# Local attention in two layers: the query norm moves from the row maximum to the exponential, and four pieces of order change

## The chip, the cores and the metric

One core of one Trainium2 chip runs the whole program. The metric is the device time of one execution in microseconds (us). The kernel before takes 2551.91 us, the median of 3 runs (2548.9 to 2557.62). All numbers of the profile come from one profiled execution on that core.

## The reference

The program computes four parts in a row on 8 sequences of 512 tokens and 256 features: an attention with decay, a feed-forward of 8 experts with a router, a causal attention with 16 heads, and at last two layers of local attention with a gated feed-forward. Only the last part is touched by the change. Cut to what matters, one of its two layers is:

```python
h = shift_token(x)
q, k, v = split(h @ wqkv)                       # 8 heads of 64
q = q / norm(q) * qs;  k = k / norm(k) * ksc    # norm over the 64 entries of a head
q, k = rotary_xpos(q, k)
sim = 8 * einsum(q, k)                          # a block of 128 rows sees itself and the block before it
sim = where(mask, -huge, sim)
o = einsum(softmax(sim), v)
x = x + o @ wo
h = layernorm(shift_token(x)) * lg + lb
a, g = split(h @ w1 + b1)
x = x + (a * gelu(g)) @ w2 + b2
```

## The kernel before, in words

The last part is `phase_layers`. A **half** is one sequence in one layer, so there are 16 halves, n = 0 to 15. The core works on the attention of half n and on the feed-forward of half n-1 at the same time. Five engines each have an instruction order written out by hand, and semaphores tie the orders together. TensorE is the engine with the most work, and its order interleaves the two halves.

**Rotation of half n** (`rotations`, one copy of the function for each engine). Tiles t = 0 to 3 are blocks of 128 tokens. For each tile TensorE's `project(n, t)` makes q, k and v in three banks (`l_free`). ScalarE squares q and k (`square(n, t, 0)` and `square(n, t, 1)`, L1949) and copies v (L1954). VectorE multiplies by the rotary tables (`turn`, L1711 and twice L1713), sums the squares (`norms`, L1721), ScalarE takes the root (`square_root`, L1961), VectorE the reciprocal (`invert`, L1727) into `inv`. GpSimd adds the two rotary products (`add(n, t, 0)` for q, `add(n, t, 1)` for k, L1591) and multiplies the keys by their inverse norm (`scale_keys`, L1529). TensorE then transposes q and k (`flip_qk(n, t)`, L2155: four transposes for q, four for k). The q part waits for `added`, the k part for `k_rotated`, which is what `scale_keys` posts. TensorE's order is `project(n, 1)`, `flip_hn(n-1)` (L2250), `flip_qk(n, 0)`, `project(n, 2)`, `flip_qk(n, 1)`, `project(n, 3)`. A call `between` inside the rotation belongs to the other half: on ScalarE it is `high_rows` (L2035 twice, L2039 twice), on VectorE `low_rows` (L1830 twice).

**Attention of half n** has eight steps j = 0 to 7 (four blocks for each of two groups of four heads), run from slots p = 0 to 8. `scores(n, j)` (L2181) fills two score banks, each with two heads. VectorE's `row_max` reads each head with one custom instruction (L1768). It adds the mask, multiplies by the negative inverse norm of the query, writes the product to `probs` and the minimum to `nmax`. ScalarE's `exps` (L1991) computes exp(nmax - x) and the row sum. VectorE inverts the sums (`invert_sums`, L1773), GpSimd scales the rows (`scale_probs`, L1618, four instructions a step), TensorE transposes (`flip`, L2202), VectorE and ScalarE copy half each out (`pT_out`, L1751 and L2003), TensorE multiplies by v (`output`, L2221), and after every second step ScalarE copies the output bank out (`oT_out`, L2009). In slot p TensorE issues, in this order, one or two blocks of `hidden` (the first feed-forward product of half n-1), `flip(n, p-2)`, `scores(n, p)` and `output(n, p-3)`. `scores(n, p)` waits until the row maxima of step p-1 have read the banks. `output(n, 2)`, `output(n, 4)` and `output(n, 6)` wait for `oT_out` 0, 1 and 2.

**Feed-forward of half n-1.** VectorE and ScalarE copy the hidden blocks out (`take_out`, L1779 and L2016). After the slots ScalarE loads the table of Gelu (L2073) and runs `gelu` (L2023), VectorE multiplies (L1787), and TensorE's `contract` uses the result. The table of Exp is loaded at L1982, that of the root at L2096.

## Time and profile before

| | |
|---|---|
| time of the profiled execution | 2551.91 us |
| its span, first to last instruction | 2550.2 us |
| TensorE busy | 2277.8 us (89%) |
| VectorE busy | 1543.9 us (61%) |
| ScalarE busy | 1313.8 us (52%) |
| GpSimd busy | 923.9 us (36%) |
| mean granted TensorE clock | 0.940 |

Engines are named PE (TensorE matmul), PEld (its weight load), DVE (VectorE), ACT (ScalarE), POOL (GpSimd) in the rows. Times are from the start of the span. An instruction's row has its start, its duration, the engine, the line of the kernel, the operation with output and inputs, and in brackets how long the engine stood idle before it and what released it. A matmul's end is modelled, and consecutive matmuls overlap. The phase of the change runs from about 1209 us to the end.

### The profile page before, as it was taken

The page shows a single profiled execution, that of the slowest core. Times are in us where ns is not written, and L with a number is a line of the kernel's source. Part 1 is how long each engine was busy: PE and PEld are TensorE (multiplying, and loading weights), DVE is VectorE, ACT ScalarE, POOL GpSimd, SP SyncE. Part 2 cuts the span into 40 slices and gives each one's busy share as a digit, 9 for nine tenths or more (in the row PEclk, how much of TensorE's full clock was granted, in tenths as well). Part 3 has the DMA queues.
Part 4 walks back from the last instruction along what each step waited for, and adds up shares of the span by engine and source line. Part 5 has one row for each costly group of instructions (what it writes and reads, how often), then busy time and mean ns, then how long its engine had stood idle before and what let it go on. Part 6 is the DMA issues. An engine that isn't in the chain of part 4 may idle for free.

```text
span 2550.2 us, 45048 instructions
## 1 busy us (share of the span) xinstructions
PE 2277.8 (89%) x15746; PEld 1730.5 (68%) x15746; DVE 1543.9 (61%) x4777; ACT 1313.8 (52%) x3211; POOL 923.9 (36%) x1363
## 2 busy tenths in 40 slices
PE   7999599996787888876699999999999999999997
PEld 4666499995444363543577777777777777777776
DVE  5555422224666658564567767776777676776764
ACT  1222133333555656554556675666755576556762
POOL 2221122213434443322543344333544445434451
PEclk9999699998787889878799999999999999999998
DMA  3222311112001020001200000000101000000000
GB/s 131 99 99 83 131 38 38 37 31 79 19 25 44 3 67 3 34 2 42 89 9 18 10 10 18 17 18 10 44 26 62 26 6 22 26 26 26 1 18 25
DMA packets 75936, 96.39 MB, mean 38 GB/s; under 512 B 6113, under 2 KB 69090, under 8 KB 75458
## 3 DMA queue, kind: packets, MB, share of 16 engines
q1 hardware_dynamic: 70786, 81.89, 9.5%
q0 software_dynamic: 3408, 9.31, 1.3%
q8 instruction: 130, 2.13, 0.3%
q10 hardware_dynamic: 1520, 2.31, 0.2%
q14 instruction: 92, 0.75, 0.1%
HBM read 62.69 MB, written 30.28 MB: 36 GB/s over the span
## 4 chain that ended last, share of the span: by engine, by line
PE 27%; DVE 9%; ACT 8%; issue 5%; POOL 3%; DMA 0%; SPq 0%; DVEq 0%; POOLq 0%; ACTq 0%
PE l_free L2106 4%; PE l_free L2108 3%; PE l_free L2107 3%; PE l_out L2221 3%; PE l_score L2181 3%; POOL l_probs L1618 2%; PE l_turned L2202 2%; DVE l_work L1787 2%; DVE l_probsT L1713 2%; DVE l_u_low L1793 1%; PE l_turned L2106 1%; PE l_turned L2107 1%; PE l_turned L2108 1%; ACT l_probs L1991 1%; PE l_turned L2155 1%
## 5 line engine op out<-in xcount | busy, mean ns | idle before, releaser
L1618 POOL TENSOR_SCALAR l_probs<-l_probs,l_rinv 128x256 f32<-128x256 f32 (+1 forms) x512 | 223.6, 458 | 228.7 <-DVE l_rinv L1773 228.6
L1051 DVE CUSTOM_DVE_ANT_0 c_raw<-cbank,c_later 128x256 f32<-128x256 f32 (+3 forms) x512 | 218.7, 487 | 73.6 <-PE cbank L1238 72.7
L1991 ACT ACTIVATE l_probs<-l_probs,l_nmax 128x256 f32<-128x256 f32 (+1 forms) x512 | 239.9, 473 | 26.1 <-DVE l_nmax L1768 26.1
L1154 ACT ACTIVATE c_cprobsT<-cbank 128x384 f32<-128x384 f32 (+1 forms) x384 | 180.9, 524 | 90.2 <-PE cbank L1264 90.1
L1768 DVE CUSTOM_DVE_ANT_0 l_probs<-l_score,mask,l_inv 128x256 f32<-128x256 f32 (+1 forms) x512 | 200.1, 447 | 28.8 <-PE l_score L2181 28.2
L2106 PE MATMUL l_free<-l_part,l_w_high 128*128 128x512 f32 x384 | 165.9, 432 | 9.6 <-DVE l_probsT L1713 6.6
L2106 PE MATMUL l_free<-l_wqkv_high,l_yT 128*128 128x512 f32 x384 | 159.4, 415 | 8.0 <-DVE l_wqkv_low L1835 7.7
L1751 DVE COPY l_probsT<-l_turned 128x512 f32<-128x512 f32 (+1 forms) x128 | 79.9, 624 | 131.9 <-PE l_turned L2202 80.9
L953 POOL TENSOR_SCALAR_AFFINE_SELECT c_cprobsT<-c_cprobsT 128x256 f32<-128x256 f32 x256 | 99.5, 412 | 160.2 <-ACT c_cprobsT L1154 158.0
L2107 PE MATMUL l_free<-l_wqkv_low,l_yT 128*128 128x512 f32 x384 | 152.7, 398 | 0.0
L2107 PE MATMUL l_free<-l_yT,l_w_high 128*128 128x512 f32 x384 | 152.4, 397 | 0.0
L2108 PE MATMUL l_free<-l_wqkv_high,l_part 128*128 128x512 f32 x384 | 152.4, 397 | 0.0
L2108 PE MATMUL l_free<-l_part,l_w_low 128*128 128x512 f32 x384 | 152.3, 397 | 0.0
L718 PE MATMUL h_bank<-m_xsT,m_w1s 128*128 128x128 f32 x1248 | 148.5, 278 | 0.4 <-issue 0.4
L718 PEld LDWEIGHTS h_bank<-m_xsT,m_w1s 128*128 128x128 f32 x1248 | 145.2, 195 | 0.8 <-issue 0.7
L2181 PE MATMUL l_score<-l_kT,l_flipped 64*128 64x256 f32 (+1 forms) x1024 | 130.4, 373 | 13.0 <-DVE l_nmax L1768 13.0
L643 POOL DMA_INDIRECT m_xs<-xn_d,source x39 | 64.4, 1652 | 214.0 <-PE xT_bank L706 181.6
L727 PE MATMUL y_bank<-w,m_hT 128*128 x624 | 141.0, 379 | 0.0
L2221 PE MATMUL l_out<-l_probsT,l_v 128*64 128x128 f32 x1792 | 128.1, 283 | 12.6 <-ACT l_oT L2009 12.6
L1264 PE MATMUL cbank<-c_cqT,c_ckT 64*128 64x256 f32 (+2 forms) x512 | 97.4, 413 | 46.5 <-ACT c_cprobsT L1154 39.3
L662 DVE TENSOR_TENSOR m_y<-y_bank,b 128x256 f32<-128x256 f32 x39 | 16.6, 425 | 200.4 <-PE y_bank L727 200.4
L693 ACT ACTIVATE m_hT<-h_bank,m_b1s 128x128 f32<-128x128 f32 x312 | 89.2, 368 | 85.0 <-PE h_bank L718 71.6
(260 smaller groups left out, 5833.5 us busy)
## 6 DMA issues: line engine op xcount, KB each, us to landing
w<-in_W1T SPq DMA_DIRECT2D x8, 1024.0 KB, 8.1
w<-in_W2T SPq DMA_DIRECT2D x8, 1024.0 KB, 11.3
l_came<-y_d SPq DMA_DIRECT2D x16, 512.0 KB, 3.8
ys_d<-m_y SPq DMA_DIRECT2D x39, 128.0 KB, 1.7
xn_d<-a_prods SPq DMA_DIRECT2D x8, 512.0 KB, 3.5
c_came<-x_d SPq DMA_DIRECT2D x8, 512.0 KB, 4.9
y_d<-c_raw SPq DMA_DIRECT2D x8, 512.0 KB, 3.7
y_d<-l_y SPq DMA_DIRECT2D x8, 512.0 KB, 2.9
```

The costliest lines, as they stand in the source:

```text
L718: last = pe.matmul(h_bank[2 * (j % 2) + h][:, f, :], w1s[j % 2][:, c, (4 * h + f) * P:(4 * h + f + 1) * P], xsT[:, j % 2, c, :], start=c = ...
L727: last = pe.matmul(y_bank[j % 2][:, 0:D], hT[:, j % 2, f, :], w, start=f == 0, stop=f == FC - 1)
L1051: last = dve.tensor_tensor_reduce(raw[:, CHUNKS - NS + s, h * 2 * P:h * 2 * P + wide], score_place("scores", u, s)[:, h * 2 * P:h * 2 * P ...
L1154: act.activation(probsT[s][:, c % 2, i, k0:k0 + w], turned_place(j, s)[:, 0:w], ACT.Exp).then_inc(probs_ready[s], 1)
L1618: pool.tensor_scalar(a, a, rinv[:, j, r, h:h + 1], 1.0, ALU.mult, ALU.mult).then_inc(normed, 1)
L1768: dve.tensor_tensor_reduce(probs[:, j % 2, r, h, 0:width], score_bank[r][:, 2 * P * h:2 * P * h + width], ban, inv[s][:, w, head:head + 1] ...
L1991: act.activation(a, a, ACT.Exp, bias=nmax[:, j, r, h:h + 1], scale=-1.0, accum_out=rsum[:, j % 2, r, h:h + 1])\
L2106: pe.matmul(out, a[0], b[0], start=start, stop=False)
L2107: pe.matmul(out, a[0], b[1], start=False, stop=False)
L2108: return pe.matmul(out, a[1], b[0], start=False, stop=stop)
L2181: last = pe.matmul(score_bank[half][:, 2 * P * h:2 * P * h + width * P], qT[s][r, p, w * P:(w + 1) * P], kT[s][r, p, k0 * P:(k0 + width) * ...
L2221: last = pe.matmul(out_bank[DH2 * half:DH2 * (half + 1), at:at + P], v[s][:, k0 + k, head:head + DH2], probsT[:, j % 2, half, 2 * h + k, : ...
```

## The change

Five things change, all in `phase_layers`.

1. `row_max` no longer multiplies by the query's inverse norm. The custom instruction gets the constant 1.0 and takes the maximum, so `probs` and `nmax` hold raw scores. A new `scaled_bias(r)` makes the bias of bank r, -nmax * inv, for its two heads in one small instruction (128x2). It is issued for bank 0 after the third of a step's four maxima, for bank 1 after the fourth, and it posts the new semaphore `bias_ready`.
2. `exps` reads the inverse norm as its per-row scale, in place of the constant -1.0, and waits for `bias_ready` of its bank, no longer for its own head's maximum.
3. The negation of `inv` at the end of VectorE's rotation (L1741) goes.
4. In `rotations` on ScalarE, VectorE and GpSimd the q part of tile t now comes before the root, reciprocal or key scaling of tile t-1, and `between` moves from tile 2 to tile 1.
5. In ScalarE's slots `oT_out` moves behind `exps` and `pT_out`, and the Gelu table is loaded in slot 8, between the last `exps` and `pT_out(n, 6)`, no longer after `oT_out(n, 2)`.

```diff
                 def rotations(n):                      # GpSimd
                     for t in range(1, NT + 1):
+                        if t < NT:
+                            add(n, t, 0)
                         if t >= 2:
                             scale_keys(n, t - 1)
                         if t < NT:
-                            add(n, t, 0)
                             add(n, t, 1)
...
                 def rotations(n, between):             # VectorE
-                    s, pair, _, _ = place(n)
                     for t in range(1, NT + 1):
+                        if t < NT:
+                            turn(n, t, 0)
                         if t >= 2:
                             invert(n, t - 1)
                         if t < NT:
-                            turn(n, t, 0)
                             turn(n, t, 1)
                             norms(n, t)
-                        if t == 2:
+                        if t == 1:
                             between()
-                    dve.wait_ge(inv_ready[s], pair * NT + NT)
-                    chain.step(dve.tensor_scalar(inv[s][:, :, 0:H2], inv[s][:, :, 0:H2], -1.0, None, ALU.mult))
...
-                    cp, w = step_of(j)
+                    def scaled_bias(r):
+                        dve.wait_ge(nmax_ready, 4 * J + 2 * r + 2)
+                        cp, w = step_of(j)
+                        unit = inv[s][:, w, 4 * cp:4 * cp + 4].rearrange("p (h r) -> p r h", r=2)
+                        dve.scalar_tensor_tensor(nmax[:, j, r, :], nmax[:, j, r, :], -1.0, unit[:, r, :], ALU.mult, ALU.mult).then_inc(bias_ready, 1)
+
                     for r in range(2):
                         dve.wait_ge(scores_ready, 2 * J + r + 1)
                         for h in range(2):
-                            head = 4 * cp + 2 * h + r
-                            dve.tensor_tensor_reduce(probs[:, j % 2, r, h, 0:width], score_bank[r][:, 2 * P * h:2 * P * h + width], ban,
-                                                     inv[s][:, w, head:head + 1], 3e38, ALU.add, ALU.min, nmax[:, j, r, h:h + 1]).then_inc(nmax_ready, 1)
+                            dve.tensor_tensor_reduce(probs[:, j % 2, r, h, 0:width], score_bank[r][:, 2 * P * h:2 * P * h + width], ban, 1.0, -3e38,
+                                                     ALU.add, ALU.max, nmax[:, j, r, h:h + 1]).then_inc(nmax_ready, 1)
+                            if r and h == 0:
+                                scaled_bias(0)
+                    scaled_bias(1)
...
                 def rotations(n, between):             # ScalarE
                     for t in range(1, NT + 1):
+                        if t < NT:
+                            square(n, t, 0)
                         if t >= 2:
                             square_root(n, t - 1)
                         if t < NT:
-                            square(n, t, 0)
                             square(n, t, 1)
                             v_out(n, t)
-                        if t == 2:
+                        if t == 1:
                             between()
...
                     for r in range(2):
+                        act.wait_ge(bias_ready, 2 * J + r + 1)
                         for h in range(2):
-                            act.wait_ge(nmax_ready, 4 * J + 2 * r + h + 1)
+                            head = 4 * cp + 2 * h + r
                             a = probs[:, j % 2, r, h, 0:width]
-                            act.activation(a, a, ACT.Exp, bias=nmax[:, j, r, h:h + 1], scale=-1.0, accum_out=rsum[:, j % 2, r, h:h + 1])\
-                               .then_inc(probs_ready, 1)
+                            act.activation(a, a, ACT.Exp, bias=nmax[:, j, r, h:h + 1], scale=inv[s][:, w, head:head + 1],
+                                           accum_out=rsum[:, j % 2, r, h:h + 1]).then_inc(probs_ready, 1)
...
                         if att:
+                            if 0 < p <= STEPS:
+                                exps(n, p - 1)
+                            if ffn and p == 8:
+                                act.preload_act_table(ACT.Gelu)
+                            if 0 <= p - FLIP_LAG < STEPS:
+                                pT_out(n, p - FLIP_LAG)
                             if p in (5, 7):
                                 oT_out(n, (p - 5) // 2)
-                            if 0 < p <= STEPS:
-                                exps(n, p - 1)
-                            if 0 <= p - FLIP_LAG < STEPS:
-                                pT_out(n, p - FLIP_LAG)
...
-                    if att and ffn:
-                        act.preload_act_table(ACT.Gelu)
```

GpSimd's order in the rotation of a half, before. L1591 is `add` and L1529 `scale_keys`. The first two rows are tile 0; the tiles after it lie in `l_work`, `l_y` and `l_work` (tiles 1, 2, 3).

```order
L1591 TENSOR_TENSOR l_probs<-l_probs,l_probsT 128x512 x2
L1529 TENSOR_TENSOR l_probs<-l_probs,l_inv 128x512
L1675 TENSOR_TENSOR l_rstd<-l_ve,minus_half 128x4
L1591 TENSOR_TENSOR l_work<-l_work,l_probsT 128x512 x2
L1529 TENSOR_TENSOR l_work<-l_work,l_inv 128x512
L1591 TENSOR_TENSOR l_y<-l_y,l_probsT 128x512 x2
L1529 TENSOR_TENSOR l_y<-l_y,l_inv 128x512
```

The same stretch in the changed kernel:

```order
L1591 TENSOR_TENSOR l_probs<-l_probs,l_probsT 128x512 x2
L1529 TENSOR_TENSOR l_probs<-l_probs,l_inv 128x512
L1676 TENSOR_TENSOR l_rstd<-l_ve,minus_half 128x4
L1591 TENSOR_TENSOR l_work<-l_work,l_probsT 128x512 x2
L1591 TENSOR_TENSOR l_y<-l_y,l_probsT 128x512
L1529 TENSOR_TENSOR l_work<-l_work,l_inv 128x512
L1591 TENSOR_TENSOR l_y<-l_y,l_probsT 128x512
L1591 TENSOR_TENSOR l_work<-l_work,l_probsT 128x512
L1529 TENSOR_TENSOR l_y<-l_y,l_inv 128x512
```

The key scaling of tile 1 now stands behind the q addition of tile 2, and that of tile 2 behind the q addition of tile 3.

ScalarE's order at the end of the slots, from step 6's exponentials on, before. L1991 is `exps`, L2003 `pT_out`, L2016 `take_out`, L2009 `oT_out`, L2023 `gelu`.

```order
L2009 ACTIVATE l_oT<-l_out 128x2x2x128
L1991 ACTIVATE l_probs,l_rsum<-l_probs,l_nmax 128x256 x4
L2003 ACTIVATE l_probsT<-l_turned 128x8x64
L2016 ACTIVATE l_flipped<-l_free 128x512
L1991 ACTIVATE l_probs,l_rsum<-l_probs,l_nmax 128x256 x4
L2003 ACTIVATE l_probsT<-l_turned 128x8x64
L2009 ACTIVATE l_oT<-l_out 128x2x2x128
L2073 ACT_TABLE_LOAD
L2023 ACTIVATE l_flipped<-l_flipped,l_b 128x512 x2
```

The same stretch in the changed kernel (L2001 is now `exps`, L2013 `pT_out`, L2019 `oT_out`, L2026 `take_out`, L2033 `gelu`):

```order
L2001 ACTIVATE l_probs,l_rsum<-l_probs,l_nmax,l_inv 128x256 x4
L2013 ACTIVATE l_probsT<-l_turned 128x8x64
L2019 ACTIVATE l_oT<-l_out 128x2x2x128
L2026 ACTIVATE l_flipped<-l_free 128x512
L2001 ACTIVATE l_probs,l_rsum<-l_probs,l_nmax,l_inv 128x256 x4
L2068 ACT_TABLE_LOAD
L2013 ACTIVATE l_probsT<-l_turned 128x8x64
L2019 ACTIVATE l_oT<-l_out 128x2x2x128
L2033 ACTIVATE l_flipped<-l_flipped,l_b 128x512 x2
```

The first output copy has moved behind step 6's exponentials, and the table load has moved ahead of the last two copies.

## Rows read from the trace of the kernel before

**Rows 1.** Stretches: us, busy us of each engine (instructions), granted clock, DMA share, GB/s.
```profile
1255.00:1260.00 5.00, 2.46 (x24) 2.12 (x24) 2.60 (x11) 3.18 (x12) 2.28 (x5) 0.57 0.02 3
1700.00:1800.00 100.00, 97.66 (x710) 79.16 (x709) 71.51 (x207) 60.48 (x146) 40.45 (x56) 1.00 0.05 17
```
**Rows 2.** Waits of PE from 1300 to 2500 us: total us, times, longest.
```profile
PE l_out L2221 <- ACT l_oT L2009: 11.8, 15, 0.8
PE l_score L2181 <- DVE l_nmax L1768: 10.5, 15, 0.8
PE l_free L2106 <- DVE l_probsT L1713: 6.6, 15, 0.5
```
**Rows 3.** PE in time, the rotation of one half.
```profile
1714.42 1.03 PE L2155 MATMUL l_turned<-ident,l_work 128*128 128x128 f32 x8
1720.77 0.50 PE L2106 MATMUL l_free<-l_part,l_w_high 128*128 128x512 f32 x1 [0.38 <-DVE l_probsT L1713]
1725.40 1.13 PE L2181 MATMUL l_score<-l_kT,l_flipped 64*128 64x256 f32 x8 [0.69 <-DVE l_nmax L1768]
```
**Rows 4.** The other engines in time, the same rotation.
```profile
1708.59 0.60 ACT L1954 ACTIVATE l_v<-l_free 128x512 f32<-128x512 f32 x1 [0.83 <-PE l_free L2108]
1711.82 0.60 ACT L1949 ACTIVATE l_probs<-l_free 128x512 f32<-128x512 f32 x1 [0.73 <-PE l_free L2108]
1715.11 1.45 ACT L2035 ACTIVATE l_hT<-l_score,l_lng 128x512 f32<-128x512 f32 x2
1717.48 0.60 ACT L1931 ACTIVATE l_flipped<-l_turned 128x512 f32<-128x512 f32 x1
...
1711.52 1.05 POOL L1529 TENSOR_TENSOR l_work<-l_work,l_inv 128x512 f32<-128x512 f32 x1 [0.91 <-DVE l_inv L1727]
1713.99 2.66 POOL L1591 TENSOR_TENSOR l_y<-l_y,l_probsT 128x512 f32<-128x512 f32 x2 [1.42 <-DVE l_probsT L1713]
```
**Rows 5.** Groups by form: count, busy us, mean ns, idle before.
```profile
L1768 DVE CUSTOM_DVE_ANT_0 l_probs<-l_score,mask,l_inv 128x256 f32<-128x256 f32 x384 | 163.2, 481 | 28.2 <-PE l_score L2181 28.2
L1051 DVE CUSTOM_DVE_ANT_0 c_raw<-cbank,c_later 128x256 f32<-128x256 f32 x128 | 46.5, 420 | 0.0
L2035 ACT ACTIVATE l_hT<-l_score,l_lng 128x512 f32<-128x512 f32 x32 | 23.1, 780 | 14.0 <-PE l_score L2250 14.0
L2023 ACT ACTIVATE l_flipped<-l_flipped,l_b 128x512 f32<-128x512 f32 x96 | 67.1, 715 | 0.3
```
**Rows 6.** The end of the slots of the same half, in time.
```profile
1753.77 0.48 DVE L1768 CUSTOM_DVE_ANT_0 l_probs<-l_score,mask,l_inv 128x256 f32<-128x256 f32 x1 [0.25 <-PE l_score L2181]
1754.18 0.48 DVE L1768 CUSTOM_DVE_ANT_0 l_probs<-l_score,mask,l_inv 128x256 f32<-128x256 f32 x1
...
1754.30 0.51 ACT L1991 ACTIVATE l_probs<-l_probs,l_nmax 128x256 f32<-128x256 f32 x1 [0.24 <-DVE l_nmax L1768]
1756.19 0.19 ACT L1991 ACTIVATION_READ_ACCUMULATOR l_probs<-l_probs,l_nmax 128x1 f32 x1
1757.54 0.60 ACT L2009 ACTIVATE l_oT<-l_out 128x512 f32<-128x512 f32 x1 [0.43 <-PE l_out L2221]
1758.15 1.28 ACT L2073 ACT_TABLE_LOAD   x1
1759.44 1.34 ACT L2023 ACTIVATE l_flipped<-l_flipped,l_b 128x512 f32<-128x512 f32 x2
...
1758.28 1.09 PE L2221 MATMUL l_out<-l_probsT,l_v 128*64 128x128 f32 x16 [0.79 <-ACT l_oT L2009]
```
**Rows 7.** Steps 1 and 2, in time: the inverse of the sums, its reader, the transposes.
```profile
1737.71 0.17 DVE L1773 RECIPROCAL l_rinv<-l_rsum 128x4 f32<-128x4 f32 x1
1737.97 1.86 POOL L1618 TENSOR_SCALAR l_probs<-l_probs,l_rinv 128x256 f32<-128x256 f32 x4 [1.08 <-DVE l_rinv L1773]
1740.09 0.71 PE L2202 MATMUL l_turned<-ident,l_probs 64*128 64x64 f32 x16
```
**Rows 8.** Half 0, PE in time.
```profile
1248.87 2.06 PE L2181 MATMUL l_score<-l_kT,l_flipped 64*128 64x256 f32 x8 [2.48 <-DVE l_nmax L1768]
```

6 lines of the change are left out of this document (4 added, 2 removed).

## The prediction, as it was put on record before the changed kernel ran

> **What bounds the kernel now.** I read the granted clock and busy time by stretches first. In a typical 100 us of the phase TensorE is busy 97.66 us at clock 1.00, and no other engine passes 72 us [rows 1]. So the phase lasts as long as TensorE's work plus its idle time, and only what adds to or takes from that idle time can move the result. Then I read who TensorE waits for. From 1300 to 2500 us, where all 15 halves with both kinds of work lie, three waits come once per half: 0.38 us before the first hidden block for VectorE's last rotary products (6.6 us in all), 0.69 us before `scores(n, 1)` for the row maxima of step 0 (10.5 us), and 0.79 us before `output(n, 6)` for `oT_out` 2 (11.8 us) [rows 2, 3, 6]. Last I read one half in time on all engines, since everything below depends on how much room lies between a producer and TensorE's next need for it. The numbers are of the half at 1704 to 1784 us. The halves alike in work show the same waits with nearly the same lengths [rows 2].
>
> **Rotation, what goes.** The reordering lets `square` and `turn` of tile 3's q start without waiting for root, reciprocal and `low_rows` of tile 2. The 0.38 us wait should go. The 0.69 us wait is behind norms, reciprocal and the negation of tile 3, all of which move forward with `turn(3, 1)`, and the negation is gone, so that one should go too. As idle time this is 1.07 us a half. In a run without a wait TensorE starts the next matmul about 0.24 us before the modelled end of the one before, so each wait costs a little more than its idle time. Bounds are 1.07 and 1.55; I take 1.3 us.
>
> **Rotation, what comes.** `flip_qk(n, 1)` starts at 1714.42, and its k part some 0.4 us later, at 1714.82 [rows 3]. It needs `scale_keys(n, 1)`. Before, that ran at 1711.52 for 1.05 us, so it was 2.2 us early [rows 4]. Now it stands behind `add(n, 2, 0)`, which needs `turn(n, 2, 0)`, which needs `square(n, 2, 0)`, which needs the q product of tile 2. That product is issued by TensorE only two products (k and v of tile 2) ahead of the transposes. From the start of that square to the start of the addition the trace has 1713.99 - 1711.82 = 2.17 us. One addition is half of 2.66 us, 1.33, and the scaling 1.05 [rows 4]. So the keys are ready at 1711.82 + 2.17 + 1.33 + 1.05 = 1716.37, and TensorE stands 1.55 us where it did not stand before. This does not depend on a guess of any new duration.
>
> It gets worse by `between`. On ScalarE `high_rows` now comes before the query and key copies of tile 0 and so before `square(n, 2, 0)`. The v copy of tile 1 starts at 1708.59 and leaves ScalarE free for the next at about 1709.1, `high_rows` takes 1717.48 - 1715.11 = 2.37 us, and the two copies after it about 0.96 us (they are of the size of the 0.60 us copies and overlap) [rows 4]. That puts the square at about 1712.4 and not 1711.82, 0.6 us later, and the keys at 1716.97. The new stall is 1.55 to 2.15 us; I take 2.15, as the order leaves nothing to fill it. The rest of the rotation then runs 2.15 us later on TensorE, which is also why the two old waits vanish surely. Net: 2.15 - 1.3 = +0.85 us a half (bounds 0 and +1.1).
>
> **The slots, one step.** The custom instruction of the row maximum loses its per-row scalar. The nearest row of the same instruction with a constant takes 420 ns against 481 at 128x256 [rows 5], so each gets 0.06 us shorter, and its spacing falls from 0.41 (1753.77 to 1754.18) to 0.35 us [rows 6]. The bias instruction is not in the trace. The nearest row is the reciprocal on 128x4: 0.17 us, with its reader starting 0.26 us after its own start [rows 7]. VectorE's work in a step therefore stays about equal: four times 0.06 saved, two times 0.1 to 0.2 added. The latency does not. Before, the first exponential starts 1754.30 - 1753.77 = 0.53 us after the first maximum [rows 6]. Now it starts after three maxima and the bias, 3 x 0.35 + 0.26 = 1.31 us. That is +0.78 us.
>
> Each exponential now reads two per-row operands, bias and scale. A group on ScalarE with two takes 780 ns at 128x512, one with a bias alone 715 [rows 5], so +0.065 us each, and 0.26 us for the four of a step (bounds 0 and 0.5). The Trainium skill (ScalarE: Activation LUTs, section What ACT_TABLE_LOAD costs) has 93 ns for each per-partition pointer operand. By that the four would cost 0.37 us, and the forecast would be 0.1 us a step later; the two groups here differ in source and function, so they don't decide between the two.
>
> So the row sums of a step come 1.0 us later. What hangs on them is thin. In step 2 GpSimd starts at 1737.97 and runs 1.86 us, so the rows are ready at 1739.83, and the transposes start at 1740.09, 0.26 us later [rows 7]. VectorE's inverse of the sums at 1737.71 was queued behind its half of `pT_out(n, 1)`, so only about 0.65 of the 1.0 us reach it. The first stall is then 0.65 - 0.26 = 0.4 us. After that VectorE's and ScalarE's loop (maxima 1.3, exponentials 2.24, inverse 0.1) is some 3.7 us, just under TensorE's 3.8 us a step, so it should not add up. The two output copies that are now behind the exponentials (slots 5 and 7) free the output bank some 0.4 us too late for `output(n, 2)` and `output(n, 4)`. But they also let the exponentials of these slots start at once. Together the slots may cost 0 to 1.3 us a half; I take 0.5, the first stall and little of the rest.
>
> **The end of the slots.** Before, the last exponentials end at 1756.38, `oT_out` 2 starts at 1757.54, and `output(n, 6)` 0.74 us later at 1758.28 [rows 6]. Now the exponentials end 1.0 us later, at 1757.4, the Gelu table takes 1.28 us, to 1758.7 [rows 6], then `pT_out(n, 6)` about 0.5 us, then `oT_out` 2, and 0.74 us on `output(n, 6)`: 1759.9. That is +1.6 us a half. The lower bound, with the exponentials on time, is 1756.38 + 1.28 + 0.5 + 0.74 = 1758.9, +0.6 us. Nothing is won for it: Gelu starts no earlier than before, and its reader `contract` did not wait for it in these halves [rows 2]. What is queued behind on ScalarE (Gelu, the next half's rows) is later by the same amount as TensorE, so it costs nothing more.
>
> **Sum.** +0.85 + 0.5 + 1.6 = +2.95 us for each of 15 halves, +44 us. Half 0 has no feed-forward to fill TensorE. There the wait before `scores(n, 1)` was 2.48 us [rows 8], which covers most of the new stall, and later steps are a chain of the engines where 1.0 us of latency shows now and then; I take +2 us (0 to 5). The sum is 2551.91 + 46 = 2598 us. The profiled execution, on which the sum is made, is the median run itself.
>
> **Rivals.**
> *A cheap version of the same.* The steps absorb everything, and the exponentials of the last step are hardly later: rotation 0.3, slots 0, end 0.7, so 15 us, 2567 to 2580. For it: TensorE's delay in the rotation gives the other engines room that I may have counted too low. Against it: the chains are short and each link is a row. Chance 0.15.
> *The clock.* After a wait of 2.48 us in half 0 eight score matmuls took 2.06 us, against 1.13 in a full half [rows 3, 8], and a stretch with TensorE half idle was granted 0.57, a mixture of the levels 1.2 and 2.4 GHz [rows 1]. If each new stall drops the clock for 3 us of work, each half pays 3 us more: +45, about 2643. Against it: one stall of 2.15 us between long busy stretches is less idle than there. Chance 0.08.
> *The table.* A mechanism of this kernel could make the load longer than 1.28 us when it stands right behind an exponential rather than a copy, by the time that the engine takes to empty. Here copy, load and Gelu follow at 1757.54, 1758.15 and 1759.44, with no gap [rows 6]. If 1.4 us came on top, that would be +21 us, 2619. Chance 0.05. The Trainium skill (ScalarE: Activation LUTs, section What ACT_TABLE_LOAD costs) counts such a drain of about 1.38 us with every load; the trace shows none that the row of the load does not already hold.
> *Faster.* TensorE never stands before the k part of `flip_qk(n, 1)`. That needs the keys before 1714.82, 1.55 us earlier than even the short chain gives, so GpSimd's order would have to matter less than it does. It turns to a gain where stall plus end cost less than the 1.3 us a half that the two old waits return. With no stall and an end cost of 0.3 it is -15 us, 2537. The price of the stall is built from rows that repeat in 15 halves, so I give this 0.05.
> *No change.* The five effects cancel within 0.3% (about 8 us, what a measurement of this kernel can tell from no change), 0.04.
>
> **How the numbers follow.** Forecast 0.63 with an own range of 2580 to 2618, cheap version 0.15, clock 0.08, table 0.05, faster 0.05, no change 0.04. The range for 8 times in 10 is 2570 to 2622. It leaves out the clock, the faster case, no change and the edge of the cheap version. Slower by over 0.3% is 0.91, within 0.04, faster 0.05.
>
> **What would show it.** In the profile after, a wait of TensorE's L2155 on GpSimd's key scaling (L1529), about 1.5 to 2.2 us, 16 times, is the first step. The waits of 10.5 and 6.6 us gone from the list are the second. The wait of `output` on `oT_out` grown from 0.79 to about 2.4 us at `output(n, 6)` is the third, with `output(n, 2)` and `output(n, 4)` joining it. The first exponential of a step 1.3 us after the first maximum is the fourth. The granted clock at 1.00 in full halves rules out the clock. I am wrong if L2155 has no wait, or if the exponentials of step 7 end no later than before.

## The result, and the profile after

The changed kernel takes 2635.16 us (median of 4 runs, 2627.0 to 2642.0), against 2550.4 us for the kernel before (4 runs, 2548.75 to 2557.62). The ratio is 1.0325, with a 95% interval of 1.0286 to 1.0365: slower by about 84 us, where +46 was forecast. The profiled execution of the changed kernel has a span of 2631.7 us.

First the place of the time, by stretches. The columns are: stretch, its length, busy us of PE, PEld, DVE, ACT and POOL (with instructions), granted TensorE clock, DMA share, GB/s. The first row of each is half 0 up to the first `flip_hn`, the second the 15 halves behind it up to the last `flip_hn`. The kernel before:

```profile
1209.00:1309.00 100.00, 71.39 (x481) 55.70 (x481) 52.19 (x165) 46.51 (x120) 46.08 (x52) 0.80 0.18 67
1309.00:2506.00 1197.00, 1156.10 (x8779) 924.24 (x8780) 854.45 (x2534) 757.07 (x1902) 518.67 (x770) 1.00 0.06 20
```

The changed kernel, the same two pieces of work:

```profile
1209.00:1316.00 107.00, 76.52 (x480) 58.96 (x480) 60.67 (x178) 49.13 (x119) 45.94 (x52) 0.73 0.18 62
1316.00:2586.00 1270.00, 1169.41 (x8781) 933.75 (x8781) 894.48 (x2761) 798.71 (x1902) 514.95 (x770) 0.99 0.06 19
```

The 15 halves are 73 us longer. TensorE's idle time in them (length less busy) goes from 40.9 to 100.6 us, +59.7 or 4.0 a half, and its busy time for the same matmuls grows by 13.3 us. Half 0 is 7 us longer, of which only 1.9 is idle time and 5.1 is the same matmuls at a lower clock, 0.73 for 0.80. So about three quarters of the loss is waiting and one quarter is the clock.

Who TensorE waits for, in the changed kernel from 1300 to 2580 us (the 15 halves). Columns: the waiting line, the one waited for, us in all, times, longest.

```profile
PE l_out L2231 <- ACT l_oT L2019: 44.7, 45, 3.5
PE l_turned L2165 <- POOL l_work L1529: 30.0, 15, 2.5
PE l_turned L2212 <- POOL l_probs L1619: 14.8, 30, 0.8
PE l_score L2191 <- DVE l_nmax L1771: 4.5, 9, 0.6
```

Against [rows 2]: the wait of the hidden block for `l_probsT` (6.6 us) is gone. The wait of `scores` for the maxima fell only from 10.5 to 4.5 us. The wait of `output` (L2231) on `oT_out` grew from 11.8 us at 15 places to 44.7 at 45. Two new ones stand beside it: the k part of `flip_qk` (L2165) on the key scaling, and a second wait per half of the transposes (L2212) on the scaled probabilities.

One half of the changed kernel in time, PE's rows with a wait alone (start, length, line, in brackets the idle time before it and its releaser):

```profile
1749.26 0.66 PE L2165 MATMUL l_turned<-ident,l_work 128*128 128x128 f32 x4 [1.92 <-POOL l_work L1529]
...
1771.10 0.71 PE L2212 MATMUL l_turned<-ident,l_probs 64*128 64x64 f32 x16 [0.16 <-POOL l_probs L1619]
1775.74 0.71 PE L2212 MATMUL l_turned<-ident,l_probs 64*128 64x64 f32 x16 [0.83 <-POOL l_probs L1619]
1781.56 1.09 PE L2231 MATMUL l_out<-l_probsT,l_v 128*64 128x128 f32 x16 [0.35 <-ACT l_oT L2019]
1790.51 0.66 PE L2231 MATMUL l_out<-l_probsT,l_v 128*64 128x128 f32 x8 [0.78 <-ACT l_oT L2019]
1796.15 1.09 PE L2231 MATMUL l_out<-l_probsT,l_v 128*64 128x128 f32 x16 [1.70 <-ACT l_oT L2019]
```

The last three are outputs 2, 4 and 6. The brackets add up to 5.74 us; the kernel before had 0.38 + 0.69 + 0.79 and a first transposes' wait of 0.18 us, 2.04 in all.

**The stall in the rotation.** The other engines ahead of 1749.26, ScalarE (`high_rows` of the forward pass L2045 and L2049, query and key copies L1937 and L1943, `square(n, 2, 0)` L1955), VectorE (`turn`, L1712) and GpSimd (addition L1591, key scaling L1529):

```profile
1741.41 1.45 ACT L2045 ACTIVATE l_hT<-l_score,l_lng 128x512 f32<-128x512 f32 x2
...
1744.75 0.61 ACT L1955 ACTIVATE l_probs<-l_free 128x512 f32<-128x512 f32 x1
...
1745.49 0.69 DVE L1712 TENSOR_TENSOR l_y<-l_free,l_scaled 128x512 f32<-128x512 f32 x1 [0.79 <-ACT l_probs L1955]
...
1746.92 1.28 POOL L1591 TENSOR_TENSOR l_y<-l_y,l_probsT 128x512 f32<-128x512 f32 x1 [3.99 <-DVE l_probsT L1714]
1748.16 1.05 POOL L1529 TENSOR_TENSOR l_work<-l_work,l_inv 128x512 f32<-128x512 f32 x1
```

From square to addition it is 2.17 us, exactly the figure of the prediction, then 1.24 and 1.05 us, and the transposes start 0.05 us after the end of the scaling. The chain is the one that was forecast, and TensorE stands 1.92 us here and 2.0 as the mean of 15.

**The end of the slots.** The rows of the same half that answer to [rows 6], ScalarE:

```profile
1792.93 0.59 ACT L2001 ACTIVATE l_probs<-l_probs,l_nmax,l_inv 128x256 f32<-128x256 f32 x1
...
1793.62 1.28 ACT L2068 ACT_TABLE_LOAD   x1
1794.92 0.60 ACT L2013 ACTIVATE l_probsT<-l_turned 128x512 f32<-128x512 f32 x1
1795.41 0.59 ACT L2019 ACTIVATE l_oT<-l_out 128x512 f32<-128x512 f32 x1
```

Last exponential, table, `pT_out`, `oT_out` follow without a gap, and output 6 starts 0.74 us behind `oT_out`. The load right behind an exponential takes 1.28 us and the next instruction starts 1.30 us after the load's start, so the rival of the table (1.4 us on top) has no place here.

**The exponentials, the maxima and the bias instruction**, groups by form (count, busy us, mean ns of one, idle before):

```profile
L2001 ACT ACTIVATE l_probs<-l_probs,l_nmax,l_inv 128x256 f32<-128x256 f32 x384 | 226.0, 591 | 82.7 <-DVE l_nmax L1766 82.6
L1771 DVE CUSTOM_DVE_ANT_0 l_probs<-l_score,mask 128x256 f32<-128x256 f32 x384 | 146.5, 419 | 22.4 <-PE l_score L2191 22.4
L1766 DVE SCALAR_TENSOR_TENSOR l_nmax<-l_nmax,l_inv 128x2 f32<-128x2 f32 x256 | 72.9, 285 | 4.4
```

The same group of exponentials in the kernel before:

```profile
L1991 ACT ACTIVATE l_probs<-l_probs,l_nmax 128x256 f32<-128x256 f32 x384 | 190.3, 499 | 26.1 <-DVE l_nmax L1768 26.1
```

The maximum takes 419 ns, where 420 was forecast. The exponential grew by 92 ns, where 65 was taken. The bias instruction takes 171 ns in the median, where 170 was taken, but 285 in the mean. The mean comes from instructions like these, VectorE (the rows of L1766; the two of L1771 are the first maxima of steps 2 and 3):

```profile
1758.82 0.67 DVE L1766 SCALAR_TENSOR_TENSOR l_nmax<-l_nmax,l_inv 128x2 f32<-128x2 f32 x1
...
1769.47 0.42 DVE L1771 CUSTOM_DVE_ANT_0 l_probs<-l_score,mask 128x256 f32<-128x256 f32 x1 [0.46 <-PE l_score L2191]
...
1770.51 0.45 DVE L1766 SCALAR_TENSOR_TENSOR l_nmax<-l_nmax,l_inv 128x2 f32<-128x2 f32 x1
...
1773.59 0.42 DVE L1771 CUSTOM_DVE_ANT_0 l_probs<-l_score,mask 128x256 f32<-128x256 f32 x1
...
2046.67 3.50 DVE L1766 SCALAR_TENSOR_TENSOR l_nmax<-l_nmax,l_inv 128x2 f32<-128x2 f32 x1
```

And GpSimd at the same times:

```profile
1758.43 1.05 POOL L1529 TENSOR_TENSOR l_work<-l_work,l_inv 128x512 f32<-128x512 f32 x1 [0.72 <-DVE l_inv L1728]
...
1769.11 1.85 POOL L1619 TENSOR_SCALAR l_probs<-l_probs,l_rinv 128x256 f32<-128x256 f32 x4 [4.56 <-DVE l_rinv L1779]
...
2046.70 3.45 POOL L1643 TENSOR_TENSOR l_w_low<-l_w_raw,l_w_high 128x1536 fp32r<-128x1536 f32 x1
```

An instruction on two numbers per row takes 0.67, 0.45 or 3.50 us and ends where GpSimd's ends, at 1759.49 beside 1759.48, at 1770.96 beside 1770.96 and at 2050.17 beside 2050.15. The first delays the fourth maximum of step 0, for which `scores(n, 1)` waits. In the second case the first exponential of step 2 starts 1.52 us behind the first maximum; in step 3, where the same instruction takes 0.16 us, it is 1.23 us. From the first maximum of step 2 to that of step 3 it is 4.12 us, above TensorE's 3.8. The third holds up the exponentials of the other two heads of a step, and TensorE waits 3.48 us for `oT_out` at 2052.59, the longest wait of the list. It is not a matter of these three: 84 of the 256 bias instructions take over 0.22 us, and every one of them ends within 0.03 us of the end of a GpSimd instruction. This agrees with the Trainium skill (SBUF — State Buffer, section Who interferes with whom): a VectorE instruction whose two inputs both lie in SBUF contends with a GpSimd instruction that reads SBUF, and the port pair that the two engines share is an exclusive lock.

**The clock.** Stretches of the changed kernel right behind the stall at 1749.26 (columns as above; the eighth figure, ahead of the last two, is the granted clock):

```profile
1752.00:1754.00 2.00, 2.00 (x6) 1.53 (x5) 1.35 (x4) 0.65 (x2) 0.00 (x0) 0.51 0.00 0
1754.00:1756.00 2.00, 2.00 (x13) 1.39 (x14) 1.16 (x4) 0.88 (x2) 1.92 (x2) 1.00 0.00 0
```

TensorE is busy in both, with 6 matmuls at 0.51 (the 1.2 GHz level) and 13 at 1.00 (2.4 GHz). Such a low stretch follows the stall in 8 of the 15 halves, and one more stands behind a wait of 1.78 us at output 6. The kernel before has two in its 15 halves, behind waits of 3.82 and 1.96 us elsewhere (L2234), and none in the rotation.

### The profile page after: what moved, and what is told of

It reads as the page before. It is cut to its first block, busy times and chain, and to the rows that moved or that the text cites. A ratio compares the mean times of both kernels' runs of the same rounds, so it can differ in the third digit from the quotient of the medians.

```text
span 2631.7 us, 45273 instructions
## 1 busy us (share of the span) xinstructions
PE 2300.4 (87%) x15746; PEld 1744.6 (66%) x15746; DVE 1592.2 (60%) x5017; ACT 1357.9 (52%) x3211; POOL 920.2 (35%) x1363
## 4 chain that ended last, share of the span: by engine, by line
PE 34%; ACT 8%; DVE 7%; issue 2%; POOL 2%; DMA 0%; SPq 0%; DVEq 0%; ACTq 0%
PE l_free L2116 5%; PE l_free L2117 5%; PE l_free L2118 5%; PE l_score L2244 4%; PE l_out L2231 3%; ACT l_probs L2001 3%; PE l_score L2191 3%; PE l_turned L2212 2%; PE l_turned L2116 2%; PE l_turned L2118 2%; PE l_turned L2117 2%; DVE l_probs L1771 2%; POOL l_probs L1619 1%; PE l_turned L2165 1%; DVE l_probsT L1714 1%
## 5 line engine op out<-in xcount | busy, mean ns | idle before, releaser
L2001 ACT ACTIVATE l_probs<-l_probs,l_nmax,l_inv 128x256 f32<-128x256 f32 (+1 forms) x512 | 287.6, 565 | 90.4 <-DVE l_nmax L1766 90.3
L1771 DVE CUSTOM_DVE_ANT_0 l_probs<-l_score,mask 128x256 f32<-128x256 f32 (+1 forms) x512 | 177.9, 385 | 22.4 <-PE l_score L2191 22.4
L2231 PE MATMUL l_out<-l_probsT,l_v 128*64 128x128 f32 x1792 | 132.1, 288 | 48.9 <-ACT l_oT L2019 48.9
L2231 PEld LDWEIGHTS l_out<-l_probsT,l_v 128*64 128x64 f32 x1792 | 101.3, 141 | 84.3 <-ACT l_probsT L2013 69.1
```

The source lines that it names most:

```text
L1771: dve.tensor_tensor_reduce(probs[:, j % 2, r, h, 0:width], score_bank[r][:, 2 * P * h:2 * P * h + width], ban, 1.0, -3e38, ALU.add, ALU.ma ...
L2001: act.activation(a, a, ACT.Exp, bias=nmax[:, j, r, h:h + 1], scale=inv[s][:, w, head:head + 1], accum_out=rsum[:, j % 2, r, h:h + 1]).then ...
L2231: last = pe.matmul(out_bank[DH2 * half:DH2 * (half + 1), at:at + P], v[s][:, k0 + k, head:head + DH2], probsT[:, j % 2, half, 2 * h + k, : ...
```

## The experiments

In all of them the kernel before ran on the same chip, with medians of 2553.3 us (2548.58 to 2559.69), 2553.98 (2546.43 to 2556.99) and 2556.15 us (2548.45 to 2561.2) in the three groups of runs. A time "against before" below is the difference to the median of its own group. The groups are the first four, the next four and the last two kernels.

**e1_math: the kernel before with the new formula alone** (maximum without the per-row scalar, bias instruction, per-row scale of the exponentials; order and slots as before).

```diff
+                            if r and h == 0:
+                                scaled_bias(0)
+                    scaled_bias(1)
...
+                            a = probs[:, j % 2, r, h, 0:width]
+                            act.activation(a, a, ACT.Exp, bias=nmax[:, j, r, h:h + 1], scale=inv[s][:, w, head:head + 1],
```

> The kernel before with the row maximum, bias and exponential changed (points 1 to 3 of the change) and all orders as before. Theory (the parts are separate delays of TensorE that nearly add): the first exponential of a step comes 0.7 to 1.0 us later and each takes 0.09 us longer, so the transposes of steps 1 and 2 wait about 1.0 us a half in place of 0.2, output 6 waits about 0.5 us more, and the wait for the row maxima of step 0 shrinks by 0.3; +1.2 us a half and +4 in half 0, about +22 us over before. Rival (the parts only hurt together, because one late step makes the next late): under +8 us alone.

Measured: 2577.36 us, +24 (ratio 1.0098, 1.0074 to 1.0123). TensorE's waits from 1300 to 2500 us:

```profile
PE l_out L2228 <- ACT l_oT L2016: 17.0, 14, 1.3
PE l_turned L2209 <- POOL l_probs L1618: 16.1, 31, 1.3
...
```

The two waits of the rotation stand as before (10.4 and 6.6 us). The later row sums alone bring the second transposes' wait (31 instead of some 15) and take the wait at output 6 to 1.25 us a half.

**e2_rotation: the kernel before with the new order of the rotation alone**, on all three engines, with `between` at tile 1.

```diff
+                        if t < NT:
+                            square(n, t, 0)
                         if t >= 2:
                             square_root(n, t - 1)
                         if t < NT:
-                            square(n, t, 0)
                             square(n, t, 1)
                             v_out(n, t)
-                        if t == 2:
+                        if t == 1:
                             between()
```

(`turn`, with `invert`, on VectorE and `add`, with `scale_keys`, on GpSimd in the same way.)

> The kernel before with the orders of the rotation changed on GpSimd, VectorE and ScalarE (point 4) and nothing else. Theory: TensorE waits 2.0 us before the k part of the transposes of tile 1, the wait of 0.38 us goes, that for the row maxima of step 0 stays at about 0.5, so +1.4 us a half, and in over half of the halves the clock falls to its lower level after the 2 us wait, as in the changed kernel (9 of 15), which costs about 1 us each time: +21 for waits, +9 for the clock, +1 in half 0, about +31 us. Rival (the fall of the clock needs the other waits of the changed kernel too): no fall in any full half, about +22 us.

Measured: 2590.52 us, +37 (ratio 1.0137, 1.0108 to 1.0166). The waits:

```profile
PE l_turned L2158 <- POOL l_work L1529: 29.9, 15, 2.5
...
PE l_score L2184 <- DVE l_nmax L1770: 2.5, 5, 0.6
```

The stall is the same 2.0 us a half. The waits grow by 29.9 and lose 6.6 + 8.0 of the two old ones, +15 us. The rest is the clock: from 1209 us to the end TensorE is busy 1280.85 us for the same 9408 matmuls that took 1255.76 before, +25 us, and a low stretch stands behind the stall in 14 of 15 halves, more often than in the whole change. The profiled execution is the slowest of the four (2598.22 us), and 5.7 us of what it takes more lie ahead of the phase, outside the change. The wait for the maxima stays in five halves, though this kernel has no bias instruction.

**e3_slots: the kernel before with the new order of ScalarE's slots alone** (output copies behind the exponentials, Gelu table ahead of the last two copies).

```diff
+                            if ffn and p == 8:
+                                act.preload_act_table(ACT.Gelu)
                             if 0 <= p - FLIP_LAG < STEPS:
                                 pT_out(n, p - FLIP_LAG)
+                            if p in (5, 7):
+                                oT_out(n, (p - 5) // 2)
```

> The kernel before with ScalarE's slots changed (point 5: output copies behind the exponentials, Gelu table before the last copies) and nothing else. Theory: output 2 and output 4 wait about 0.4 us each, output 6 about 0.6 us more than its 0.79; +1.4 us a half, about +20 us. Rival (without the later exponentials the output copies are still in time, and only the table costs): +0.6 us a half, about +9 us.

Measured: 2561.05 us over 10 runs, +8 (ratio 1.0024, 1.0011 to 1.0036). The wait list has

```profile
PE l_out L2221 <- ACT l_oT L2009: 25.8, 45, 1.4
```

against 11.8 and 15 times in [rows 2]. The waits at outputs 2 and 4 are there (0.35 us each), as the theory wanted and its rival did not. The one at output 6 is 1.0 instead of 0.79 us, where +0.6 was expected. The waits grew by 14 us, less than the theory's 21, and the time by 8, the rival's number; the other 6 us stand in TensorE's busy time, 1250.18 us for the 9408 matmuls against 1255.76. This trace has no low stretch in the 15 halves, where the kernel before has two, which may be a part of it; the rest is open.

**e4_pool_back: the changed kernel with GpSimd's order as before** (`scale_keys` ahead of `add(n, t, 0)`).

```diff
-                        if t < NT:
-                            add(n, t, 0)
                         if t >= 2:
                             scale_keys(n, t - 1)
                         if t < NT:
+                            add(n, t, 0)
                             add(n, t, 1)
```

> The changed kernel with GpSimd's rotation order set back (key scaling of tile t-1 ahead of the q addition of tile t). Theory (the order on GpSimd makes the stall of the transposes): the key scaling then waits only for the inverse norm, which VectorE makes right after the first three products of tile 2's q, so the wait of 2.0 us becomes 0.8 to 0.9 and the clock does not fall: -1.2 us a half and -9 for the clock, about -26 us against the changed kernel, near 2608. Rival (the stall is made by ScalarE, whose LayerNorm rows now come before the square of tile 2, and VectorE's inverse behind it): the wait stays above 1.7 us and the time within 8 us of the changed kernel's.

Measured: 2601.92 us (ratio to before 1.0196, 1.017 to 1.0221), 33 us less than the changed kernel. The waits:

```profile
PE l_turned L2164 <- POOL l_work L1529: 14.9, 15, 1.5
...
PE l_score L2190 <- DVE l_nmax L1770: 0.8, 1, 0.8
```

The stall is halved, to 1.0 us a half, and no stretch at the lower clock follows it. The other 1.0 us stays: on VectorE the reciprocal of tile 1 still stands behind the q products of tile 2. The wait for the maxima is gone in all halves but one. With GpSimd's old order the last step of `norms` of tile 3 takes 0.17 us in 14 halves; in the fifteenth it takes 1.03 us, and that half has the wait of 0.83. The first bias instruction of step 0 is now ahead of the key scaling and takes 0.16 us instead of 0.67; the second takes 0.82 us beside it, but the fourth maximum is already done.

**e5_between_back: e2_rotation with `between` left at tile 2.**

```diff
-                        if t == 1:
+                        if t == 2:
                             between()
```

> e2_rotation with the other half's LayerNorm rows (`between`) set back from tile 1 to tile 2 on ScalarE and VectorE. Theory: the chain of the k part starts 0.6 us earlier, so the wait of 2.0 us before it becomes 1.4 to 1.5, which is still below what makes the clock fall in most halves; the wait before the first hidden block may come back at 0.3. About -0.4 us a half and most of the clock's 15 us back: near 2575. Rival (the two other engines' rows do not matter for the k part): the wait stays at 2.0 and the time within 8 us of e2_rotation's 2590.

Measured: 2570.29 us, +16 (ratio 1.0067, 1.0051 to 1.0084). The waits:

```profile
PE l_turned L2158 <- POOL l_work L1529: 20.1, 15, 1.4
...
PE l_score L2184 <- DVE l_nmax L1770: 8.3, 15, 0.7
```

The stall is 1.34 us a half, 0.65 less than with `between` at tile 1, which is the 0.6 us that the prediction had counted for `high_rows`. No low stretch stands behind it, and the 9408 matmuls take 1260.14 us. The medians of this kernel and of e2_rotation are 20 us apart, their profiled spans 28. In the profiled executions e2_rotation has 9.8 us more stall, 5.8 less wait for the maxima, and 20.7 more busy time: there the last 0.65 us of the stall cost more by the clock than by themselves.

**e6_pointer: the kernel before, the exponentials' scale of -1.0 read from a column in memory** instead of a constant. Nothing else is changed, and the values are the same.

```diff
-                            act.activation(a, a, ACT.Exp, bias=nmax[:, j, r, h:h + 1], scale=-1.0, ...
+                            act.activation(a, a, ACT.Exp, bias=nmax[:, j, r, h:h + 1], scale=minus_one[:], ...
```

> The kernel before, but the exponential reads its scale of -1 from a column in memory, one value per row, in place of the constant. Theory: each exponential takes 92 ns longer (591 in place of 499 at 128x256, as in the changed kernel), 0.37 us a step; it eats the room of 0.26 us before the transposes, so +0.2 to +0.5 us a half, +3 to +8 us. Rival (the longer exponentials of the changed kernel come from the bias or the new data, not from the second operand): 499 ns as before and no change in time.

Measured: 2554.86 us over 10 runs (ratio 1.0005, 0.9993 to 1.0017): no difference in time, where 3 to 8 us were expected. The group:

```profile
L1993 ACT ACTIVATE l_probs<-l_probs,l_nmax,l_minus_one 128x256 f32<-128x256 f32 x384 | 225.8, 592 | 16.0 <-DVE l_nmax L1769 15.9
```

592 ns against 499: the per-row scale costs 93 ns by itself, in the same function and shape. That is the figure of the Trainium skill (ScalarE: Activation LUTs, section What ACT_TABLE_LOAD costs) for a per-partition pointer operand, and not the 65 ns that I drew from two groups of other shapes. By itself it hides wholly; 0.37 us a step is within the room that the slots before had.

**e7_gpsimd_light: the changed kernel, GpSimd's scaling of the probabilities cut to 8 columns.** It leaves out the rest of the normalisation. One run.

```diff
-                            a = probs[:, j % 2, r, h, 0:width]
+                            a = probs[:, j % 2, r, h, 0:8]
```

> The changed kernel with GpSimd's scaling of the probabilities cut to 8 of the 128 or 256 columns; it leaves out the normalisation of the others. Theory (the bias instruction on VectorE stands while a GpSimd instruction runs): its mean falls from 285 ns to 160 to 200, those issued beside the long weight splits stay long, and the root's sum (L1723), beside the rotary additions, stays as long as it was, up to 1.1 us. Rival (the bias instruction is slow by itself, by its wait for the maxima just written): the mean stays above 260.

Measured: 2627.4 us, 8 less than the changed kernel's median but within its four runs (2627.0 to 2642.0), so no gain is shown. The waits, to 2500 us as in the other lists, here 14 halves:

```profile
PE l_out L2231 <- ACT l_oT L2019: 49.2, 42, 2.0
...
PE l_score L2191 <- DVE l_nmax L1771: 7.6, 13, 1.4
```

The transposes no longer wait for GpSimd, and the time comes back at output 2, whose wait grows from 0.35 to 1.06 us. So the scaling itself holds back nothing that the loop of VectorE and ScalarE doesn't hold back as well; the excess shows at whichever instruction of TensorE comes next. The idle time of the 15 halves falls by 3 us only. The bias instruction still takes 258 ns in the mean, where the theory wanted 160 to 200 and its rival over 260; its median fell from 171 to 160. Its ends decide: in this run too each one over 0.22 us (73) ends within 0.03 us of the end of a GpSimd instruction. The 32 that ended with the scaling are gone, but 45 instead of 30 now end with the addition behind it (L1629), and the 16 beside the key scaling and the 4 beside the weight splits are left. So the instruction is not slow by itself, and to lighten one neighbour gave it another.

**e8_tile3_between1: the kernel before with two small pieces of the new order.** Tile 3's q part goes first on ScalarE and VectorE, and `between` stands at tile 1. Tile 2, GpSimd, the formula and the slots stay as before.

```diff
+                        if t == NT - 1:
+                            square(n, t, 0)
                         if t >= 2:
                             square_root(n, t - 1)
-                        if t < NT:
+                        if t < NT - 1:
                             square(n, t, 0)
...
-                        if t == 2:
+                        if t == 1:
                             between()
```

> The kernel before with only tile 3's q part ahead of tile 2's root and reciprocal on ScalarE and VectorE, and `between` at tile 1; GpSimd's order, the maxima and the slots as before. Theory (only GpSimd's order and tile 2 make the stall): no wait before the k part, the wait of 0.38 us gone, that of 0.69 us down to 0.3 or less: -0.9 us a half, about -14 us against before (2537). Rival (the rows at tile 1 delay tile 2's inverse and so the keys of tile 1, as in e2): a wait of 0.3 to 0.6 us before the k part, and no change in time.

Measured: 2539.26 us (2535.18 to 2543.2, 4 runs), -15 (ratio 0.994, 0.9924 to 0.9957), faster than both kernels. The waits:

```profile
PE l_out L2227 <- ACT l_oT L2015: 11.8, 15, 0.8
...
PE l_free L2112 <- DVE l_yT L1833: 3.0, 1, 3.0
```

The 0.38 us wait is gone in every half, the one of 0.69 us is at most 0.12, and nothing has taken their place but one wait of 3.0 us. The idle time of the 15 halves falls by 16 us, which is the whole gain.

**e9_tile3: the same with `between` back at tile 2.**

```diff
-                        if t == 1:
+                        if t == 2:
                             between()
```

> The kernel before, with tile 3's q part alone issued ahead of tile 2's root and reciprocal on ScalarE and VectorE, and between still at tile 2. Theory (the 0.38 us wait hangs on where between stands, the 0.69 us wait on tile 3's q part): the wait before scores(n, 1) of 0.69 us goes, the wait of 0.38 us before the first hidden block stays or comes back in part: 10.5 us less idle in 15 halves at most, 2541 to 2547 us against some 2553. Rival (the kernel with both edits gained all its 15 us by the order of tile 3): about 2539 us, both waits gone. A second rival, that TensorE's time saved there is given back at the slots: no change, 2551 to 2555 us.

Measured: 2558.54 us over 12 runs, +2 (ratio 1.0017, 1.0004 to 1.0031). The theory and its first rival had wanted a gain. The second rival has the number, no change, but not the place: the slots' waits are as before. The waits:

```profile
PE l_score L2187 <- DVE l_nmax L1771: 17.5, 15, 1.2
...
PE l_free L2112 <- DVE l_probsT L1713: 5.1, 15, 0.4
```

The order of tile 3 gains nothing alone, and the wait for the maxima grows from 0.69 to 1.16 us. Its trace shows why. VectorE, at the end of the rotation (L1711 the first q product of tile 3, L1744 the negation, L1771 the first maximum):

```profile
1720.13 0.69 DVE L1711 TENSOR_TENSOR l_work<-l_free,l_scaled 128x512 f32<-128x512 f32 x1 [0.76 <-ACT l_work L1952]
...
1724.75 0.61 DVE L1744 TENSOR_SCALAR l_inv<-l_inv 128x32 f32<-128x32 f32 x1
1725.39 0.35 DVE L1771 CUSTOM_DVE_ANT_0 l_probs<-l_score,mask,l_inv 128x128 f32<-128x128 f32 x1
```

Tile 3's q product (first row) starts 1.50 us before the first hidden block, just as in the kernel before (1719.27 to 1720.77). Its square is held by `high_rows` and the copies on ScalarE, wherever root stands. Behind it the reciprocal of tile 2 now comes late, GpSimd's addition of tile 3 with it, and the negation, 0.18 us before, takes 0.61 beside that addition. So the q part of tile 3 is freed only where `between` moves too. Whether `between` at tile 1 alone would do as well was not run.

**e10_slots_back: the changed kernel with ScalarE's slots as before.**

```diff
+                            if p in (5, 7):
+                                oT_out(n, (p - 5) // 2)
                             if 0 < p <= STEPS:
                                 exps(n, p - 1)
-                            if ffn and p == 8:
-                                act.preload_act_table(ACT.Gelu)
                             if 0 <= p - FLIP_LAG < STEPS:
                                 pT_out(n, p - FLIP_LAG)
-                            if p in (5, 7):
-                                oT_out(n, (p - 5) // 2)
```

> The changed kernel with ScalarE's slots as they were: output copies ahead of the exponentials, the table load behind the last output copy. Measured alone on the kernel before, the new slots cost 8 us. Theory (the parts work on each other: with the longer exponentials and the later row sums, the copies behind the exponentials reach output 2, 4 and 6 as 0.35, 0.75 and 1.7 us, 2.8 us a half, of which the maths alone gives 1.3 at output 6): about 1.5 us a half saved, -22 us, 2613 us. Rival (the parts only add up; the rest of the time is elsewhere): -8 us, 2627 us.

Measured: 2609.56 us (ratio to before 1.0213, 1.0194 to 1.0233). Against the changed kernel's 1.0325 that is 1.1% or 28 us less. The waits:

```profile
PE l_turned L2165 <- POOL l_work L1529: 30.0, 15, 2.5
PE l_out L2231 <- ACT l_oT L2019: 16.8, 14, 1.3
```

The slots' new order is worth +8 us on the kernel before and +28 on the rest of the change. The wait on `oT_out` falls from 44.7 us to 18.0 over the 15 halves (the list ends at 2500 us, ahead of the last one); e1_math has 18.2. So the copies behind the exponentials cost more once the exponentials are late. Of the 20 us of difference 10 are idle time of TensorE (22.6 us against 12.6 in the 15 halves); the others are busy time, and open. The stall of 2.0 us is the same as in the changed kernel, yet a low stretch follows it in 4 halves only.

## Why the prediction missed

The direction was right and the range was not: 2635 lies above 2622. The steps in the prediction's own order:

**Rotation, what goes.** The 0.38 us wait went. The step that said both waits vanish "surely" failed for the second: it stays as 0.5 to 0.6 us in 8 halves and as 0.16 in one. The reasoning counted the chain norms, reciprocal, maxima at its old durations. But GpSimd's k addition of tile 3, which the new order puts behind the key scaling of tile 2, now runs beside the last step of `norms` (L1723). e5_between_back shows it, without the formula, the slots and the move of `between`:

```profile
1728.57 1.29 POOL L1591 TENSOR_TENSOR l_work<-l_work,l_probsT 128x512 f32<-128x512 f32 x1
1728.78 1.12 DVE L1723 TENSOR_SCALAR l_ss<-l_ss 128x16 f32<-128x16 f32 x1
```

In the kernel before this step took 0.25 us. Of the kernels with the new order on VectorE for all tiles, each has the wait (0.2 us and more) in just those halves in which this step takes 0.8 us or more: all 15 in e5_between_back, 11 in e10_slots_back, 8 in the changed kernel, 5 in e2_rotation, one in e4_pool_back. In the changed kernel the seven halves without it are all among the eight in which TensorE has just run at the lower clock. So a part of this gain was paid for by the clock. The bias instruction of step 0 takes 0.67 us beside the key scaling of tile 3, but it does so in e1_math too, in the old order. Term: -1.3 forecast, about -0.8 a half measured (17.1 us of the two waits before, 4.5 after).

**Rotation, what comes.** 2.15 forecast, 2.0 measured, each link with its forecast duration. e5_between_back confirms the share of `between` at 0.65 us. The prediction laid the rest on GpSimd's order; e4_pool_back shows that this order is worth 1.0 us and that the other 1.0 stays without it.

**The slots, one step.** This term was mis-sized most: 0.5 us a half, and it measured 2.0 (11.0 us more on the scaled probabilities and some 19 us at outputs 2 and 4 over the 15 halves). Two sentences failed. The first stall was put at 0.4 us, for row sums that come 1.0 us later. In step 2 they came 0.99 later by the maxima and the bias instruction (1.52 against 0.53; 0.70 where no GpSimd instruction held it) and 0.37 by the exponentials, where 0.26 was taken, and the transposes' wait grew by 0.65 (0.83 against 0.18). The other is "some 3.7 us, just under TensorE's 3.8 us a step, so it should not add up". With the exponentials as measured the loop is 3.8 even in the quiet (1773.59 to 1777.41), and 4.12 in the step where GpSimd held the bias instruction, so there was no room left for anything. The consequences for outputs 2 and 4 stood in the text ("free the output bank some 0.4 us too late"), and were then set off against a gain at the exponentials. They came at 0.35 and some 0.76 us, and once at 3.48. e10_slots_back against e3_slots shows that there is no such gain: the same move costs 22.6 us of idle time and not 12.6 once the exponentials are late.

**The end of the slots.** Chain right, no drain. The wait at output 6 went from 0.79 to 1.7 us, +0.9, where +1.6 was forecast. The forecast counted from the old times of the exponentials; TensorE had by then been held up at outputs 2 and 4, so part of the lateness was already paid there. Slots and end together were forecast at 2.1 us and measured 2.9.

**The sum of the 15 halves.** Forecast +44 us, +2.95 a half. Measured idle time +59.7, +4.0 a half, by the terms -0.8, +2.0, +2.0 and +0.9. The rest, 13.3 us, is the clock.

**The clock** was a rival with a chance of 0.08 and a price of 3 us in each half. It comes in 8 of 15 halves and costs about 1 us a half in the mean. Its mechanism was right and was left out of the sum, and its price was too high, 45 us for the 13 that were measured. Neither miss alone would have left the range, which ends at 2622: the forecast of 2598 with the clock's 13 us and half 0's 5 is 2616, and with the idle time as measured (59.7 for 44) it is 2614. Only both together pass it. The argument against it, "less idle than there", was a comparison of two cases without anything between; e5_between_back (1.34 us, no low clock) and e2_rotation (2.0 us, low in nearly every half) now give two points in full halves. The length of the stall does not decide alone: with the same 2.0 us low stretches follow in 14 halves of e2_rotation, 8 of the changed kernel and 4 of e10_slots_back. What makes the difference is open.

**Half 0.** +2 forecast, +7 measured, and again the clock: 5.1 us of it are busy time. Its waits moved more than they grew; three of the bias instructions stand 1.7 to 3.0 us behind weight splits on GpSimd.

**Do the parts add up?** The three parts alone cost +24, +37 and +8, 69 us, against 84 for all. Formula and rotation together (e10_slots_back) cost 53, 8 less than their sum, and the slots 28 (by the ratios) instead of 8 on top. In the profiled executions the idle time of TensorE in the 15 halves grows by 18.1 us with the formula, by 15.1 with the rotation and by 37.0 with both, so the waits do not save on each other. The missing 8 us are busy time: +0.2, +23.1 and +8.7 us, by the 14 low stretches behind the stall against 4. As the four runs of e2_rotation alone lie 15 us apart, this may be chance. The rival of a gain was priced at -15 us, with no stall, both old waits gone and 0.3 us a half at the end of the slots. e8_tile3_between1, on a kernel that leaves out the pieces that make the stall, measured the same number, but without the 0.3; that they agree so closely is luck.

## What to carry to other kernels

When a loop of two helper engines is within a few per cent of the bound engine's step, don't price its growth at nothing: sum the new durations again with the least favourable row, and ask which of the bound engine's instructions shows the excess, as it moves on from one to the next until it finds one (e7_gpsimd_light). A small instruction on the path between two engines must be priced by its neighbour as well as by itself: look up what GpSimd runs beside it. And a step moved ahead of another helps only where nothing else holds its input: here moving `between` away from the queries' copies, together with the q part of tile 3, gave 15 us, the same order without it nothing, and the same order applied to tile 2 and GpSimd too cost 37.

## What the runs showed of the hardware that I had not expected

A VectorE instruction of 128x2 with both inputs in SBUF took from 0.15 to 3.50 us. In the changed kernel 84 of 256 took over 0.22 us, and each of these ended within 0.03 us of the end of a GpSimd instruction. A `tensor_scalar` of 128x16 took 1.11 us and one of 128x32 0.61 us in the same way, where 0.25 and 0.18 were their quiet times. A per-row scale in ScalarE's exponential costs 93 ns at 128x256 and 92 at 128x128 (397 to 489). The granted clock fell to its lower level behind the waits of 1.9 to 2.5 us in the rotation in 14, 8 and 4 of 15 halves (e2_rotation, the changed kernel, e10_slots_back), and in these traces behind none of the waits of 1.0 us (e4_pool_back) and 1.34 us (e5_between_back) in the same place.
